# Spectral product of a fused FFT-convolution kernel: one inverse matmul instead of two, with an extra combine step on the other engines

## The chip, the cores and the metric

The kernel runs on one core of one Trainium2 chip. The metric is the device time of one execution in microseconds (us). Beside it stands the span of one profiled execution, from its first to its last instruction.

## The reference

What is computed is `x + L0(gn(x))`, and then the same with a second, spectral layer L1. Only L0 is touched by the change. Cut to what matters:

```python
q = _proj_heads(xn, Wq, bq)          # 8x8 patch convolutions, 2048 -> 16384 features
k = _proj_heads(xn, Wk, bk)
v = _proj_heads(xn, Wv, bv)
q_fft = jnp.fft.rfft2(_x_to_patch(q))          # per 8x8 patch, per head, per channel
k_fft = jnp.fft.rfft2(_x_to_patch(k))
out = jnp.fft.irfft2(q_fft * k_fft, s=(P, P))  # circular convolution of q and k
out = _ln(_patch_to_x(out), ln2_scale, ln2_bias)   # over the 32 channels d
y = _patch_conv(v * out, Wo, bo)
return y + x
```

There are 32 channels d, 8 heads, 64 pixels in a patch, and 128 patches ("tokens"). All arithmetic is float32.

## The kernel before

The large operands are the weights Wq, Wk, Wv and Wo: 32 channels of 4 MB each. They are streamed once, in loads of 1 MB, into a ring of four slots (`ring`). One *tile* is the weight block of one channel of one projection; it is worked through in 8 *subs* of 128x1024, two to a slot. For each sub three engines work one after another:

- ScalarE (ACT, `split`, line 356) rounds the sub to `w_hi`. It waits for the load, and for PE to be done with the sub eight places earlier, whose buffer it takes (`mm_done`).
- VectorE (DVE, `split`, line 641) makes `w_lo`, the rest that rounding left, and so frees the ring slot for the next load, which SP issues (line 287).
- TensorE (PE, `blocks`, lines 897 to 899) does six matmuls of 512 columns: for each of its two 512-wide blocks, x_hi by w_hi, x_hi by w_lo and x_lo by w_hi.

The kernel has four stages: a start (normalisation, splitting of x); the q/k stage, a loop over the 32 channels with one Wq tile and one Wk tile per pass (`qk` on every engine); the v/o stage, which alternates Wv and Wo tiles and accumulates the output; and an end that holds layer L1.

The order of the work of each engine is written out by hand. In the q/k stage the spectra of channel d-1 are worked on while the tiles of channel d pass, hung between the subs at fixed places (`if u == ...`). For channel e = d-1 the chain is this:

- ACT copies the finished sums out (`row_q`, `row_k`, line 395), PE turns them (`turn`, line 916), DVE adds the bias (`q_col`, `k_col`, line 648) into `col_buf`.
- PE multiplies by the forward DFT matrix `fwd`: `q_spectrum` (line 922) into one PSUM bank, `k_spectrum` (line 927, behind sub 5 of the Wq tile) into another. In each bank, rows 0 to 63 hold the real parts of the modes of two heads, rows 64 to 127 the imaginary parts. Modes that are their own mirror image have no imaginary part, and two of them share a pair of rows.
- ACT copies the q spectrum to `q_spec` (line 412), and with its halves exchanged to `q_swap` (lines 414 and 416), at three places: Wq tile subs 5 and 6, Wk tile sub 0.
- DVE multiplies the k spectrum by both: `product_re` behind sub 5 of the Wk tile (line 665) and `product_im` behind sub 6 (line 668).
- PE's `back` (lines 932 and 933), behind sub 1 of the Wk tile, applies one inverse matrix to each product and adds the two in PSUM.
- DVE takes the result out (`centre`, line 677), and sums of it and of its squares (ACT, line 400) are kept for the second layer norm.

Each engine runs its own list, and ACT and DVE run ahead of PE: when PE is at sub 5 of the Wq tile, ACT can be at sub 5 of the Wk tile, eight subs on. So the place "Wk tile sub 5" of DVE and "Wk tile sub 1" of PE are not the same moment: DVE's comes first.

The hand-over between the q/k stage and the v/o stage is written out singly: the tile `V_FIRST` (Wv of channel 0), then `v_tile(1)`, between whose subs DVE finishes the last channel, the mean and the variance (`mean_and_variance`, `deviation`), and the first normalised channel (`norm`, `times_v`, `o_low`), for which the first Wo tile waits.

Of the kernel before, what the change touches and what calls it, by code (L numbers as in the profile page):

```python
# [20 lines left out]
HEADS, DIM = 8, 32  # L21
# [19 lines left out]
QP = 4  # L41
NQ = SP16 // QP
K_AT = 24
SMALL = 3 * DIM * CH + 2 + 2 * DIM


def dft_constants():

    pi, pj = np.divmod(np.arange(PIX), P)
    eye = np.eye(128)  # L50
    batch = np.arange(TOK) // (GH * GW)
    batch_sum = (batch[:, None] == batch[None]) / (PIX * CG * GH * GW)

    own = [(u, v) for u in range(P) for v in range(P) if (-u % P, -v % P) == (u, v)]
    pair = [(u, v) for u in range(P) for v in range(P) if (u, v) < (-u % P, -v % P)]
    ang = lambda uv: 2 * np.pi * ((uv[0] * pi + uv[1] * pj) % P) / P
    fwd, inv_re, inv_im = (np.zeros((PIX, PIX)) for _ in range(3))
    half, singles = PIX // 2, len(own) // 2  # L60
    for i, uv in enumerate(own):
        r = i // singles * half + i % singles
        fwd[:, r] = np.cos(ang(uv))
        inv_re[r] = np.cos(ang(uv)) / PIX
    for i, uv in enumerate(pair):
        r = singles + i
        fwd[:, r], fwd[:, half + r] = np.cos(ang(uv)), -np.sin(ang(uv))
        inv_re[r], inv_re[half + r] = 2 * np.cos(ang(uv)) / PIX, -2 * np.cos(ang(uv)) / PIX
        inv_im[r] = inv_im[half + r] = -2 * np.sin(ang(uv)) / PIX

    def heads(a, pixels):
        b = np.zeros((HP, PIX, HP, PIX))
        for h in range(HP):
            b[h, :, h] = a
        by_pixel = lambda c: np.moveaxis(c, 0, 1).reshape(128, -1)
        by_mode = lambda c: np.moveaxis(c.reshape(HP, 2, half, -1), 0, 1).reshape(128, -1)
        rows, cols = (by_pixel, by_mode) if pixels == 0 else (by_mode, by_pixel)
        b = rows(b.reshape(HP, PIX, 128))
        return cols(np.ascontiguousarray(b.T).reshape(HP, PIX, 128)).T

    start = [heads(fwd, 0), heads(inv_re, 1), heads(inv_im, 1), eye, batch_sum]


    gh, gw = np.divmod(np.arange(PIX), P)
    grid = 2 * np.pi * (np.outer(gh, gh) + np.outer(gw, gw)) / P
    tw = 2 * np.pi * (np.outer(pi, gh) + np.outer(pj, gw)) / H
    fold = np.array([(a, b) for a in range(FOLD) for b in range(FOLD)])
    ph = 2 * np.pi * (np.outer(pi, fold[:, 0]) + np.outer(pj, fold[:, 1])) / P
    by_batch = lambda a: np.kron(np.eye(B), a)
    grid_fwd = np.concatenate([by_batch(np.cos(grid)), by_batch(-np.sin(grid))], 1)  # L90
    c1, s1 = np.cos(ph), np.sin(ph)
    two = lambda r, i: np.kron(np.eye(2), np.stack([r, i], -1).reshape(PIX, AB * 2))
    weight = np.where((np.tile(gw, B)[:, None] == 0) & (fold[:, 1] == 0)[None], 1.0, 2.0) / (H * W)

    inv = np.zeros((16, AB, 2, SG, 2, NQ, 16, QP))
    for o in range(16):
        for g in range(SG):
            for q in range(NQ):
                at = g * SP16 + q * QP
                c, s = c1[at:at + QP].T, s1[at:at + QP].T  # L100
                inv[o, :, 0, g, 0, q, o], inv[o, :, 1, g, 0, q, o] = c, -s
                inv[o, :, 0, g, 1, q, o], inv[o, :, 1, g, 1, q, o] = s, c
    end = [
        grid_fwd, np.tile(np.cos(tw), (2, 1)), np.tile(np.sin(tw), (2, 1)),
        two(c1, -s1), two(s1, c1),
        np.tile(np.cos(tw).T, (B, 1)), np.tile(np.sin(tw).T, (B, 1)),
        by_batch(np.cos(grid)), -by_batch(np.cos(grid)), -by_batch(np.sin(grid)),
        np.repeat(weight, 2, 1), inv.reshape(128, -1),
    ]
    return (np.ascontiguousarray(np.concatenate(start, 1).astype(np.float32)),  # L110
            np.concatenate(end, 1).astype(np.float32))
# [5 lines left out]
def program(nc, x, Wq, Wk, Wv, Wo, bo, modes, conv_b, small_const, start_const, end_const, out):  # L117
# [4 lines left out]
    with ctx:  # L122
# [21 lines left out]
        ring = sb("ring", [128, SLOTS, PIECE * 512])  # L144
        x_hi = sb("x_hi", [128, KC, TOK], f32r)
        x_lo = sb("x_lo", [128, KC, TOK], f32r)
        o_hi = sb("o_hi", [128, M], f32r)
        o_lo = nc.alloc_sbuf_tensor_at("o_lo", [128, M], f32r, offset=q_swap_at)
        resid = sb("resid", [128, FEAT])
        row_buf = sb("row_buf", [128, M])  # L150
# [3 lines left out]
        prod_im = sb("prod_im", [128, M])  # L154
        sum_y = sb("sum_y", [128, M])
        sum_sq = sb("sum_sq", [128, M])
        const = sb("const", [128, 5, 128])
        small = sb("small", [128, SMALL])
        bias_col = small[:, 0:3 * DIM * CH].rearrange("p (n d j) -> p n d j", n=3, d=DIM)
        ln1_col = small[:, 3 * DIM * CH:3 * DIM * CH + 2]  # L160
        ln2_row = small[:, 3 * DIM * CH + 2:].rearrange("p (n d) -> p n d", n=2)
        stat = sb("stat", [128, 256])
        bank = [ctx.enter_context(nc.psum_tensor(f"bank{i}", [128, 512], f32)) for i in range(8)]

        fwd, inv_re, inv_im, ident, batch_mean = (const[:, i, :] for i in range(5))
        Q_ACC, K_ACC, COL, Q_SPEC, K_SPEC, BACK, SQ = (0, 1, 2, 3, 4, 6, 7)
        Y0 = 4
        flat = ring[:, :, :].rearrange("p a b -> p (a b)")
# [77 lines left out]
        gn_ready, resid_ready = sem("gn_ready"), sem("resid_ready")  # L246
        row_ready, col_turned, col_ready = sem("row_ready"), sem("col_turned"), sem("col_ready")
        q_spec_mm, q_spec_ready, k_spec_mm = sem("q_spec_mm"), sem("q_spec_ready"), sem("k_spec_mm")
        prod_ready, back_mm, y_ready = sem("prod_ready"), sem("back_mm"), sem("y_ready")
        sq_ready, sums_ready = sem("sq_ready"), sem("sums_ready")  # L250
        v_row, v_col, v_bias = sem("v_row"), sem("v_col"), sem("v_bias")
        ln_centred, ln_scaled, ln_done, o_ready = sem("ln_centred"), sem("ln_scaled"), sem("ln_done"), sem("o_ready")
# [30 lines left out]
        def _(sp):  # L283
# [12 lines left out]

            for h in range(2):
                sp.dma_start(xt[:, h * FEAT // 2:(h + 1) * FEAT // 2], x[:, h * FEAT // 2:(h + 1) * FEAT // 2]).then_inc(x_in[h], 16)
            sp.dma_start(const[:, :, :], start_const.rearrange("p (a b) -> p a b", a=5)).then_inc(const_in, 16)
            qk(0)  # L300
            qk(1)
            with sp.Fori(2, DIM) as d:
# [42 lines left out]
        def _(act):  # L345
# [60 lines left out]
                row_out(2 * d + 1, K_ACC, subs_before((d + 1, 0)))  # L406

            def q_spectrum(d, part):
                if part == 0:
                    act.wait_ge(q_spec_mm, d + 1)  # L410
                    need(act, prod_ready, d)
                    s_.activation(q_spec[:, :], bank[Q_SPEC][:, :], ACT.Copy)
                if part == 1:
                    s_.activation(q_swap[0:64, :], bank[Q_SPEC][64:128, :], ACT.Copy)
                if part == 2:
                    s_.activation(q_swap[64:128, :], bank[Q_SPEC][0:64, :], ACT.Copy).then_inc(q_spec_ready, 1)

# [4 lines left out]
            def qk(d, before):  # L424
# [12 lines left out]
                for u in range(SUBS):  # L437
                    split((d, 1), u)
                    if before == 1:
                        resid_group(SUBS + u)  # L440
                    if u == 0 and before:
                        q_spectrum(d - 1, 2)
                    if u == 7:
                        row_q(d)
# [32 lines left out]
            for u in range(SUBS):  # L477
                split(v_tile(1), u)
                if u == 2:
                    squares(DIM - 1)  # L480
                if u == 3:
                    act.wait_ge(col_turned, 2 * DIM)
                    v_out(0, subs_before(v_tile(1)))
                if u == 4:
                    act.wait_ge(dve_step, DVE_VAR)
                    s_.activation(prod_im[:, :], sum_sq[:, :], ACT.Sqrt).then_inc(act_step, 1)
                if u == 5:
                    scale_ln(0)
            o_high(0, 0)

# [57 lines left out]
        def _(dve):  # L548
# [109 lines left out]
                dve.wait_ge(q_spec_mm, e + 1)  # L658
                with_bias(col_buf[:, :], 1, e).then_inc(col_ready, 1)

            def product_re(e):
                dve.wait_ge(k_spec_mm, e + 1)
                dve.wait_ge(q_spec_ready, e + 1)
                need(dve, back_mm, e)
                v.tensor_tensor(prod_re[:, :], bank[K_SPEC][:, :], q_spec[:, :], ALU.mult)

            def product_im(e):
                v.tensor_tensor(prod_im[:, :], bank[K_SPEC][:, :], q_swap[:, :], ALU.mult).then_inc(prod_ready, 1)

# [15 lines left out]
            def qk(d, before):  # L687
# [15 lines left out]
                for u in range(SUBS):  # L703
# [3 lines left out]
                    if u == 2 and before:  # L707
                        k_col(d - 1)
                    if u == 5 and before:
                        product_re(d - 1)  # L710
                    if u == 6 and before:
                        product_im(d - 1)

            for d in range(3):
                qk(d, d)
# [4 lines left out]
            for u in range(SUBS):  # L720
# [7 lines left out]
                    add_sq(last - 1)  # L728
                if u == 6:
                    k_col(last)  # L730
            product_re(last)
            product_im(last)


            def mean_and_variance():
# [32 lines left out]
            for u in range(SUBS):  # L768
                split(v_tile(1), u)
                if u == 2:  # L770
                    centre(last)
                    add_y(last)
                if u == 3:
                    mean_and_variance()
                if u == 4:
                    deviation()
                if u == 5:
                    norm(0)
                if u == 6:
                    times_v(0)  # L780
            o_low(0)

            def o_part(d):
# [84 lines left out]
        def _(pe):  # L868
# [60 lines left out]
            def back(e):  # L929
                pe.wait_ge(prod_ready, e + 1)  # L930
                need(pe, y_ready, e)
                t_.matmul(bank[BACK][:, :], inv_re, prod_re[:, :], start=True, stop=False)  # L932
                t_.matmul(bank[BACK][:, :], inv_im, prod_im[:, :], start=False, stop=True).then_inc(back_mm, 1)  # L933

            def qk(d, first=False):
                need(pe, row_ready, 2 * d - 1)
# [31 lines left out]
            for u in range(SUBS):  # L968
# [2 lines left out]
                    turn(2 * DIM - 1)  # L971
                if u == 4:
                    k_spectrum(DIM - 1)
                if u == 6:
                    back(DIM - 1)
            pe.wait_ge(col_ready, 2 * DIM)
            for u in range(SUBS):
# [169 lines left out]
```

## Time and profile before

| | us |
|---|---|
| median of three runs | 1760.9 (1757.22 to 1762.01) |
| the profiled execution, its own time | 1762.3 |
| its span | 1760.5 |
| PE busy in it | 1677.5 |
| DVE busy | 1521.1 |
| ACT busy | 1239.1 |

Busy time is that in which an engine had an instruction at work. The profile names a line of the kernel, an engine, the tile written and the tiles read, and, for idle time ahead of an instruction, what ended it. PEld is TensorE's loading of stationary operands, which runs beside its matmuls. A float32 matmul (the DFT ones) shows as two instructions; the "x2" in a row is one such product.

### The profile page before, as it was taken

To read this page: it belongs to the slowest core of one execution; us is meant where nothing else is said; L and a number is where in the kernel's file an instruction comes from. 1 tells how busy PE (TensorE), PEld (TensorE's weight loads), DVE (VectorE), ACT (ScalarE), POOL (GpSimd) and SP (SyncE) were. 2 spreads that over 40 slices of the span, in tenths; PEclk is the share of its full clock that TensorE was granted. 3 is DMA by queue.
4 is the path that set the end of the run, shared out by engine and by line. 5 is a ranking of instruction groups with operands and counts; after the bars stand their busy time and mean duration, and the time that the engine had idled before them with its cause. 6 is when DMAs were issued, how large, how long until landed. Compare 5 with 4: busy or idle time off the path is not lost.

```text
span 1760.5 us, 23926 instructions
## 1 busy us (share of the span) xinstructions
PE 1677.5 (95%) x7286; PEld 1310.9 (74%) x7286; DVE 1521.1 (86%) x1580; ACT 1239.1 (70%) x1384; POOL 18.8 (1%) x26
## 2 busy tenths in 40 slices
PE   2999999999999999999989999999999998999988
PEld 2777777777777777777757777777777776777676
DVE  7888888888888888888888999999999987998673
ACT  4877777777777777777656777777777767777521
POOL 0000000000000000000000000000000000000021
PEclk9999999999999999999989999999999998999889
DMA  4988888888888888888858999999999999999600
GB/s 188 362 319 313 332 313 314 326 321 310 322 325 313 317 331 310 315 328 313 307 193 328 358 351 352 356 358 352 356 360 355 359 334 360 353 346 352 245 1 25
DMA packets 75268, 544.51 MB, mean 309 GB/s; under 512 B 8370, under 2 KB 8499, under 8 KB 9396
## 3 DMA queue, kind: packets, MB, share of 16 engines
q1 hardware_dynamic: 74964, 543.02, 82.9%
q10 hardware_dynamic: 288, 1.28, 0.2%
q8 instruction: 9, 0.15, 0.0%
q14 instruction: 7, 0.06, 0.0%
HBM read 543.22 MB, written 1.05 MB: 309 GB/s over the span
## 4 chain that ended last, share of the span: by engine, by line
PE 58%; DMA 19%; DVE 11%; issue 6%; ACT 5%; DVEq 0%; POOL 0%; SPq 0%; ACTq 0%; POOLq 0%
PE bank L897 16%; PE bank L899 15%; PE bank L898 15%; DMA ring<-in_L_conv_Wo 9%; DMA ring<-in_L_conv_Wv 9%; DVE w_lo L641 7%; ACT w_hi L356 4%; PE bank L927 2%; PE bank L916 2%; PE bank L932 2%; PE bank L922 2%; PE bank L933 2%; PE bank L1064 1%; DVE prod_re L752 1%; DVE prod_im L648 1%
## 5 line engine op out<-in xcount | busy, mean ns | idle before, releaser
L641 DVE TENSOR_TENSOR w_lo<-ring,w_hi 128x1024 fp32r<-128x1024 f32 x1024 | 1212.8, 1221 | 159.3 <-ACT w_hi L356 152.8
L356 ACT ACTIVATE w_hi<-ring 128x1024 fp32r<-128x1024 f32 x1024 | 1049.8, 1054 | 374.0 <-PE bank L899 211.8
L897 PE MATMUL bank<-w_hi,x_hi 128*128 128x512 f32 x1536 | 650.8, 424 | 20.1 <-DVE w_lo L641 19.7
L899 PE MATMUL bank<-w_hi,x_lo 128*128 128x512 f32 x1536 | 603.7, 393 | 0.0
L898 PE MATMUL bank<-w_lo,x_hi 128*128 128x512 f32 x1536 | 603.4, 393 | 0.0
L897 PEld LDWEIGHTS bank<-w_hi,x_hi 128*128 128x128 f32 x1536 | 290.6, 189 | 110.7 <-DVE w_lo L641 45.4
L898 PEld LDWEIGHTS bank<-w_lo,x_hi 128*128 128x128 f32 x1536 | 291.0, 189 | 78.2 <-issue 23.0
L899 PEld LDWEIGHTS bank<-w_hi,x_lo 128*128 128x128 f32 x1536 | 290.3, 189 | 62.9
L897 PE MATMUL bank<-w_hi,o_hi 128*128 128x512 f32 x512 | 212.4, 415 | 13.5 <-DVE w_lo L641 12.7
L898 PE MATMUL bank<-w_lo,o_hi 128*128 128x512 f32 x512 | 202.0, 395 | 0.0
L899 PE MATMUL bank<-w_hi,o_lo 128*128 128x512 f32 x512 | 202.0, 394 | 0.0
L897 PEld LDWEIGHTS bank<-w_hi,o_hi 128*128 128x128 f32 x512 | 97.4, 190 | 59.1 <-DVE w_lo L641 36.3
L899 PEld LDWEIGHTS bank<-w_hi,o_lo 128*128 128x128 f32 x512 | 97.2, 190 | 21.7
L898 PEld LDWEIGHTS bank<-w_lo,o_hi 128*128 128x128 f32 x512 | 97.6, 191 | 17.7 <-issue 0.2
L648 DVE TENSOR_TENSOR col_buf<-bank,small 128x512 f32<-128x512 f32 x64 | 43.8, 684 | 1.1 <-PE bank L916 1.1
L395 ACT ACTIVATE row_buf<-bank 128x512 f32<-128x512 f32 x64 | 40.8, 637 | 0.8
L916 PE MATMUL bank<-const,row_buf 128*128 128x128 f32 x256 | 38.4, 273 | 2.0 <-ACT row_buf L395 2.0
L916 PEld LDWEIGHTS bank<-const,row_buf 128*128 128x128 f32 x256 | 31.7, 140 | 10.4 <-ACT row_buf L395 2.4
L927 PE MATMUL bank<-col_buf,const 128*128 128x512 f32 x64 | 32.7, 593 | 0.6 <-DVE col_buf L648 0.6
L922 PE MATMUL bank<-col_buf,const 128*128 128x512 f32 x64 | 32.8, 593 | 0.5 <-DVE col_buf L648 0.5
L933 PE MATMUL bank<-prod_im,const 128*128 128x512 f32 x64 | 32.7, 592 | 0.0
L932 PE MATMUL bank<-prod_re,const 128*128 128x512 f32 x64 | 32.6, 591 | 0.0
(139 smaller groups left out, 754.9 us busy)
## 6 DMA issues: line engine op xcount, KB each, us to landing
ring<-in_L_conv_Wq SPq DMA_DIRECT2D x128, 1024.0 KB, 4.8
ring<-in_L_conv_Wk SPq DMA_DIRECT2D x128, 1024.0 KB, 4.9
ring<-in_L_conv_Wv SPq DMA_DIRECT2D x128, 1024.0 KB, 7.2
ring<-in_L_conv_Wo SPq DMA_DIRECT2D x128, 1024.0 KB, 7.2
store<-in_L_conv_kernel SPq DMA_DIRECT2D x1, 2048.0 KB, 19.1
store<-in_end_const SPq DMA_DIRECT2D x1, 1556.0 KB
store<-in_x SPq DMA_DIRECT2D x2, 512.0 KB, 7.4
store<-in_L_conv_bo ACTq DMA_DIRECT2D x1, 1024.0 KB, 9.4
```

Of the source, the lines that this page charges most:

```text
L356: s_.activation(w_hi[:, u % SPLITS, :], ring[:, slot, bass.ts(u % 2, SUB * 512)], ACT.Copy).then_inc(hi_done, 1)
L395: s_.activation(to_chunks(row_buf), from_tile(acc), ACT.Copy).then_inc(row_ready, 1)
L641: v.tensor_tensor(w_lo[:, u % SPLITS, :], ring[:, u // 2, bass.ts(u % 2, SUB * 512)], w_hi[:, u % SPLITS, :].bitcast(f32), ALU.subtract).t ...
L648: return v.tensor_tensor(chunks(out_), chunks(bank[COL][:, :]), b.unsqueeze(2).to_broadcast([128, CH, TOK]), ALU.add)
L897: t_.matmul(acc, a_hi, hi, start=start, stop=False)
L898: t_.matmul(acc, a_hi, lo, start=False, stop=False)
L899: last = t_.matmul(acc, a_lo, hi, start=False, stop=stop)
L916: last = t_.transpose(bank[COL][:, bass.ts(j, 128)], row_buf[:, bass.ts(j, 128)], ident)
L922: t_.matmul(bank[Q_SPEC][:, :], fwd, col_buf[:, :], start=True, stop=True).then_inc(q_spec_mm, 1)
L927: t_.matmul(bank[K_SPEC][:, :], fwd, col_buf[:, :], start=True, stop=True).then_inc(k_spec_mm, 1)
L932: t_.matmul(bank[BACK][:, :], inv_re, prod_re[:, :], start=True, stop=False)
L933: t_.matmul(bank[BACK][:, :], inv_im, prod_im[:, :], start=False, stop=True).then_inc(back_mm, 1)
```

## The change

The self-mirrored modes are kept as half sums and half differences in their two rows, so that the same complex product rule holds for them and for the paired modes. The whole complex product is then finished ahead of the inverse matrix, and there is one inverse matmul. Four operands are prepared for this by ACT: `q_spec` now holds the real half twice (two half-height copies), `q_swap` the imaginary half twice, with the sign from a column `im_sign` on the upper copy, and `k_swap` is the k spectrum with its halves exchanged (two half-height copies, behind sub 5 of the Wk tile). DVE's product is now two multiplications and an addition that waits for them, all behind sub 5. At the hand-over, several steps move by one sub. The start constants shrink by one 128x128 matrix.

```diff
-        o_hi = sb("o_hi", [128, M], f32r)
+        k_swap_at = -(-nc.sbuf_base // 32) * 32
+        k_swap = sb("k_swap", [128, M])
+        o_hi = nc.alloc_sbuf_tensor_at("o_hi", [128, M], f32r, offset=k_swap_at)
-        const = sb("const", [128, 5, 128])
+        const = sb("const", [128, 4, 128])
...
             def q_spectrum(d, part):
+                q = bank[Q_SPEC]
                 if part == 0:
                     act.wait_ge(q_spec_mm, d + 1)
                     need(act, prod_ready, d)
-                    s_.activation(q_spec[:, :], bank[Q_SPEC][:, :], ACT.Copy)
+                    s_.activation(q_spec[0:64, :], q[0:64, :], ACT.Copy)
+                    s_.activation(q_spec[64:128, :], q[0:64, :], ACT.Copy)
                 if part == 1:
-                    s_.activation(q_swap[0:64, :], bank[Q_SPEC][64:128, :], ACT.Copy)
+                    s_.activation(q_swap[0:64, :], q[64:128, :], ACT.Copy, scale=im_sign[64:128, :])
                 if part == 2:
-                    s_.activation(q_swap[64:128, :], bank[Q_SPEC][0:64, :], ACT.Copy).then_inc(q_spec_ready, 1)
+                    s_.activation(q_swap[64:128, :], q[64:128, :], ACT.Copy).then_inc(q_spec_ready, 1)
+
+            def swap_k(e):
+                act.wait_ge(k_spec_mm, e + 1)
+                s_.activation(k_swap[0:64, :], bank[K_SPEC][64:128, :], ACT.Copy)
+                s_.activation(k_swap[64:128, :], bank[K_SPEC][0:64, :], ACT.Copy).then_inc(k_swapped, 1)
...
                     split((d, 1), u)
                     if before == 1:
                         resid_group(SUBS + u)
+                    if u == 5 and before:
+                        swap_k(d - 1)
...
             for u in range(SUBS):
                 split(v_tile(1), u)
                 if u == 2:
+                    swap_k(DIM - 1)
+                if u == 3:
                     squares(DIM - 1)
-                if u == 3:
+                if u == 4:
...
-            def product_re(e):
-                dve.wait_ge(k_spec_mm, e + 1)
+            def product(e):
                 dve.wait_ge(q_spec_ready, e + 1)
                 need(dve, back_mm, e)
+                dve.wait_ge(k_swapped, e + 1)
                 v.tensor_tensor(prod_re[:, :], bank[K_SPEC][:, :], q_spec[:, :], ALU.mult)
-
-            def product_im(e):
-                v.tensor_tensor(prod_im[:, :], bank[K_SPEC][:, :], q_swap[:, :], ALU.mult).then_inc(prod_ready, 1)
+                v.tensor_tensor(prod_im[:, :], k_swap[:, :], q_swap[:, :], ALU.mult).then_inc(cross_ready, 1)
+                dve.wait_ge(cross_ready, e + 1)
+                v.tensor_tensor(prod_re[:, :], prod_re[:, :], prod_im[:, :], ALU.add).then_inc(prod_ready, 1)
...
                     if u == 5 and before:
-                        product_re(d - 1)
-                    if u == 6 and before:
-                        product_im(d - 1)
+                        product(d - 1)
...
-            product_re(last)
-            product_im(last)
...
             for u in range(SUBS):
                 split(v_tile(1), u)
                 if u == 2:
+                    product(last)
+                if u == 3:
                     centre(last)
                     add_y(last)
-                if u == 3:
+                if u == 4:
                     mean_and_variance()
-                if u == 4:
+                if u == 5:
                     deviation()
-                if u == 5:
+                if u == 6:
                     norm(0)
-                if u == 6:
-                    times_v(0)
+            times_v(0)
             o_low(0)
...
-                t_.matmul(bank[BACK][:, :], inv_re, prod_re[:, :], start=True, stop=False)
-                t_.matmul(bank[BACK][:, :], inv_im, prod_im[:, :], start=False, stop=True).then_inc(back_mm, 1)
+                t_.matmul(bank[BACK][:, :], inv, prod_re[:, :], start=True, stop=True).then_inc(back_mm, 1)
...
-                if u == 6:
+                if u == 7:
                     back(DIM - 1)
```

## Rows read from the trace of the kernel before

**Rows 1.** Stretches: start:end, length, busy us of PE, PEld, DVE, ACT, POOL, clock, DMA.

```profile
55.00:81.30 26.30, 25.11 (x101) 19.36 (x102) 21.65 (x21) 24.81 (x39) 0.00 (x0) 0.94 0.95 366
...
521.95:548.23 26.28, 26.28 (x113) 20.33 (x112) 23.09 (x24) 19.75 (x22) 0.00 (x0) 1.00 0.85 320
...
945.14:1440.00 494.86, 484.91 (x2105) 382.86 (x2104) 458.46 (x441) 371.57 (x400) 0.00 (x0) 1.00 0.97 356
```

**Rows 2.** Who waited for whom, 107.6 to 890 us: total us, times, longest.

```profile
ACT w_hi L356 <- PE bank L899: 186.7, 291, 2.0
...
DVE w_lo L641 <- ACT w_hi L356: 96.1, 175, 4.3
```

**Rows 3.** Instruction groups, 100 to 860 us: busy, mean ns, idle ahead of it.

```profile
L897 PE MATMUL bank<-w_hi,x_hi 128*128 128x512 f32 x925 | 401.5, 434 | 0.0
```

**Rows 4.** Who waited for whom, 945 to 1440 us.

```profile
ACT w_hi L356 <- DMA ring<-in_L_conv_Wv: 78.1, 56, 3.2
```

**Rows 5.** PE in order of time in one pass: start, us, what.

```profile
521.95 1.02 PE L927 MATMUL bank<-col_buf,const 128*128 128x512 f32 x2
...
528.30 1.02 PE L932 MATMUL bank<-prod_re,const 128*128 128x512 f32 x2
529.15 1.02 PE L933 MATMUL bank<-prod_im,const 128*128 128x512 f32 x2
```

**Rows 6.** Line 932 over the run: ns min/median/max, first and last start.

```profile
L932 PE MATMUL bank<-prod_re,const x64: 590/591/592, 81.5 to 892.6; 128*128 128x512 f32 x64
```

**Rows 7.** DVE in order of time in one pass; in brackets idle before and releaser.

```profile
520.38 0.69 DVE L648 TENSOR_TENSOR col_buf<-bank,small 128x512 f32<-128x512 f32 x1
...
524.38 0.68 DVE L665 TENSOR_TENSOR prod_re<-bank,q_spec 128x512 f32<-128x512 f32 x1
525.49 1.23 DVE L641 TENSOR_TENSOR w_lo<-ring,w_hi 128x1024 fp32r<-128x1024 f32 x1 [0.43 <-ACT w_hi L356]
526.64 0.68 DVE L668 TENSOR_TENSOR prod_im<-bank,q_swap 128x512 f32<-128x512 f32 x1
...
532.69 1.23 DVE L641 TENSOR_TENSOR w_lo<-ring,w_hi 128x1024 fp32r<-128x1024 f32 x1 [1.28 <-ACT w_hi L356]
```

**Rows 8.** DVE in order of time at the hand-over.

```profile
889.57 0.69 DVE L665 TENSOR_TENSOR prod_re<-bank,q_spec 128x512 f32<-128x512 f32 x1 [1.03 <-PE bank L927]
...
898.37 0.69 DVE L738 TENSOR_TENSOR prod_im<-sum_y 128x512 f32<-128x512 f32 x1
899.09 0.69 DVE L739 SCALAR_TENSOR_TENSOR sum_sq<-prod_im,sum_sq 128x512 f32<-128x512 f32 x1
```

**Rows 9.** ACT groups over the whole run: busy us, mean ns, idle ahead.

```profile
L460 ACT ACTIVATE q_spec<-prod_re,small 128x512 f32<-128x512 f32 x32 | 25.6, 801 | 9.1 <-DVE prod_re L754 9.1
...
L466 ACT ACTIVATE o_hi<-col_buf 128x512 fp32r<-128x512 f32 x32 | 19.7, 617 | 12.4 <-PE bank L899 10.6 <-DVE col_buf L762 1.7
...
L414 ACT ACTIVATE q_swap<-bank 64x512 f32<-64x512 f32 x32 | 19.1, 596 | 0.8
```

**Rows 10.** ACT in order of time in one pass.

```profile
512.12 1.06 ACT L356 ACTIVATE w_hi<-ring 128x1024 fp32r<-128x1024 f32 x1 [0.71 <-PE bank L899]
...
522.15 1.06 ACT L356 ACTIVATE w_hi<-ring 128x1024 fp32r<-128x1024 f32 x1 [0.30 <-PE bank L899]
524.40 1.06 ACT L356 ACTIVATE w_hi<-ring 128x1024 fp32r<-128x1024 f32 x1 [1.20 <-PE bank L899]
```

**Rows 11.** PE in order of time at the hand-over.

```profile
888.51 1.02 PE L927 MATMUL bank<-col_buf,const 128*128 128x512 f32 x2
...
892.14 1.02 PE L932 MATMUL bank<-prod_re,const 128*128 128x512 f32 x2
...
909.65 0.79 PE L897 MATMUL bank<-w_hi,x_hi 128*128 128x512 f32 x1 [5.48 <-DVE w_lo L641]
...
922.28 0.80 PE L897 MATMUL bank<-w_hi,o_hi 128*128 128x512 f32 x1
```

**Rows 12.** PE in order of time in the first pass with spectra.

```profile
75.09 1.13 PE L927 MATMUL bank<-col_buf,const 128*128 128x512 f32 x2 [0.65 <-DVE col_buf L648]
```

More of the change, by code:

```diff
@@ L43 @@
 K_AT = 24
-SMALL = 3 * DIM * CH + 2 + 2 * DIM
+SMALL = 3 * DIM * CH + 2 + 2 * DIM + 1
 def dft_constants():
@@ L58, in dft_constants @@
     ang = lambda uv: 2 * np.pi * ((uv[0] * pi + uv[1] * pj) % P) / P
-    fwd, inv_re, inv_im = (np.zeros((PIX, PIX)) for _ in range(3))
+    fwd, inv = (np.zeros((PIX, PIX)) for _ in range(2))
     half, singles = PIX // 2, len(own) // 2
[L61 to L64, printed above, removed]
+    for i, (a, b) in enumerate(zip(own[:singles], own[singles:])):
+        both, diff = np.cos(ang(a)) + np.cos(ang(b)), np.cos(ang(a)) - np.cos(ang(b))
+        fwd[:, i], fwd[:, half + i] = both / 2, diff / 2
+        inv[i], inv[half + i] = both / PIX, diff / PIX
     for i, uv in enumerate(pair):
@@ L67, in dft_constants @@
         fwd[:, r], fwd[:, half + r] = np.cos(ang(uv)), -np.sin(ang(uv))
-        inv_re[r], inv_re[half + r] = 2 * np.cos(ang(uv)) / PIX, -2 * np.cos(ang(uv)) / PIX
-        inv_im[r] = inv_im[half + r] = -2 * np.sin(ang(uv)) / PIX
+        inv[r], inv[half + r] = 2 * np.cos(ang(uv)) / PIX, -2 * np.sin(ang(uv)) / PIX
     def heads(a, pixels):
@@ L79, in heads @@
         return cols(np.ascontiguousarray(b.T).reshape(HP, PIX, 128)).T
-    start = [heads(fwd, 0), heads(inv_re, 1), heads(inv_im, 1), eye, batch_sum]
+    start = [heads(fwd, 0), heads(inv, 1), eye, batch_sum]
     gh, gw = np.divmod(np.arange(PIX), P)
@@ L160, in program @@
         ln1_col = small[:, 3 * DIM * CH:3 * DIM * CH + 2]
-        ln2_row = small[:, 3 * DIM * CH + 2:].rearrange("p (n d) -> p n d", n=2)
+        ln2_row = small[:, 3 * DIM * CH + 2:SMALL - 1].rearrange("p (n d) -> p n d", n=2)
+        im_sign = small[:, SMALL - 1:SMALL]
         stat = sb("stat", [128, 256])
         bank = [ctx.enter_context(nc.psum_tensor(f"bank{i}", [128, 512], f32)) for i in range(8)]
-        fwd, inv_re, inv_im, ident, batch_mean = (const[:, i, :] for i in range(5))
+        fwd, inv, ident, batch_mean = (const[:, i, :] for i in range(4))
         Q_ACC, K_ACC, COL, Q_SPEC, K_SPEC, BACK, SQ = (0, 1, 2, 3, 4, 6, 7)
@@ L248, in program @@
         q_spec_mm, q_spec_ready, k_spec_mm = sem("q_spec_mm"), sem("q_spec_ready"), sem("k_spec_mm")
-        prod_ready, back_mm, y_ready = sem("prod_ready"), sem("back_mm"), sem("y_ready")
+        k_swapped, cross_ready, prod_ready = sem("k_swapped"), sem("cross_ready"), sem("prod_ready")
+        back_mm, y_ready = sem("back_mm"), sem("y_ready")
         sq_ready, sums_ready = sem("sq_ready"), sem("sums_ready")
@@ L298, in _ @@
                 sp.dma_start(xt[:, h * FEAT // 2:(h + 1) * FEAT // 2], x[:, h * FEAT // 2:(h + 1) * FEAT // 2]).then_inc(x_in[h], 16)
-            sp.dma_start(const[:, :, :], start_const.rearrange("p (a b) -> p a b", a=5)).then_inc(const_in, 16)
+            sp.dma_start(const[:, :, :], start_const.rearrange("p (a b) -> p a b", a=4)).then_inc(const_in, 16)
             qk(0)
@@ L770, in _ @@
                 if u == 2:
+                    product(last)
+                if u == 3:
                     centre(last)
                     add_y(last)
-                if u == 3:
+                if u == 4:
                     mean_and_variance()
-                if u == 4:
+                if u == 5:
                     deviation()
-                if u == 5:
+                if u == 6:
                     norm(0)
-                if u == 6:
-                    times_v(0)
+            times_v(0)
             o_low(0)
@@ L1131 @@
         [np.tile(arrays[f"L0_conv_ln1_{n}"], 4)[:, None] for n in ("scale", "bias")] +
-        [np.tile(arrays[f"L0_conv_ln2_{n}"], (128, 1)) for n in ("scale", "bias")], 1))
+        [np.tile(arrays[f"L0_conv_ln2_{n}"], (128, 1)) for n in ("scale", "bias")] +
+        [np.where(np.arange(128) % (PIX // 2) < 2, 1, -1).astype(np.float32)[:, None]], 1))
     conv_b = np.tile(np.repeat(arrays["L1_conv_conv_b"], QP), NQ)
```

## The prediction

> **What bounds the kernel now.** I read the page first, then the busy time by stretches, to see whether the stages have different limits. They have. In one pass of the q/k stage, 26.28 us, PE is busy for all of it, DVE for 23.09 and ACT for 19.75; in the v/o stage PE is busy for 98% and the DMA engines for 97%, at 356 GB/s [rows 1]. Busy shares alone don't say who waits for whom, so I read the waits next. In the q/k stage ACT waits 186.7 us for PE to give back buffers, DVE waits 96.1 us for ACT [rows 2], and PE's first matmul of each block has no idle time ahead of it in 760 us [rows 3]. That is a chain held back from its end: PE sets the pace, and the other two stop because their eight buffers are full. In the v/o stage the longest wait is ACT's for the weights to land, 78.1 us on one of the two matrices in 495 us [rows 4]: there the DMA sets the pace, and the change moves none of its bytes. So the change is priced as PE time in the q/k stage, provided that the work it gives to ACT and DVE still lies in their idle time.
>
> **What it removes.** Per channel one inverse product. In the order of PE's work the first of the two begins at 528.30 and the second at 529.15 [rows 5]: one product holds PE for 0.85 us (the durations of the records overlap, so the distance of the starts is the price). There are 32 of them, two records to each, from 81.5 to 892.6 us [rows 6]: 26.15 us apart on average over 31 steps, the length of a pass. Of these, 30 lie in passes that PE bounds (30 x 0.85 = 25.5 us), one in the first pass with spectra, one at the hand-over; those two are worked out on their own.
>
> **What it adds to DVE.** The two multiplications stay. The addition behind them waits for the second; the nearest row is a pair in which one instruction also waits for the one ahead, whose starts lie 0.72 us apart [rows 8]. DVE's pass becomes 23.09 + 0.72 = 23.81 us of work, in a pass of 26.28 - 0.85 = 25.43 us: 1.6 us stay free, if its waits can move. Without that cover it costs 0.72 us a pass, 22 us in all (a rival below); with it nothing. I take nothing, because DVE's present gaps are ones that ACT's wait for PE passes on [rows 2].
>
> **What it adds to ACT.** A half-height copy takes 596 ns, as much as a full one, 617 [rows 9]. The q spectrum needs four in place of three, and `swap_k` two more: 3 x 0.6 = 1.8 us. The upper `q_swap` copy gets its sign from a column; the layer-norm scaling with two such columns takes 801 ns [rows 9], so one is (801 - 617) / 2 = 0.09 us. ACT's pass becomes 19.75 + 1.9 = 21.6 of 25.43 us. What matters is where it stands:
> - The extra `q_spec` copy, 0.6 us, comes ahead of a split that now waits 0.71 us for PE [rows 10]. It fits.
> - `swap_k` stands behind the split that begins at 522.15 and ends at 523.21; the next begins at 524.40, after 1.20 us of waiting for PE [rows 10]. The k spectrum that it waits for begins on PE at 521.95 [rows 5], and at the hand-over, where DVE waited for just this, it could be read 1.06 us after its start (888.51 to 889.57) [rows 8, 11]. So the copies start at 523.2 and end near 524.4: 1.2 us in a hole of 1.20. The ACT splits queued behind it, and with them DVE and PE, are not delayed.
> - The 0.09 us moves `k_col` back. It ends at 521.07 [rows 7], and PE takes its result at 521.95 [rows 5]: 0.88 us less 0.09, still early.
>
> **The new wait.** DVE's product now waits for `k_swapped`, with the splits of Wk subs 6 and 7 queued behind it. DVE reaches this point at 524.38 [rows 7], the copies end near 524.4: no wait to speak of. All three instructions then take 0.68 + 0.69 + 0.72 = 2.1 us, to 526.5; before, the second product ended at 527.32, since a split lay in between [rows 7]. PE wants the result at 528.30 [rows 5]. The slack grows from 1.0 to 1.8 us. The split of sub 6 moves from 525.49 to 526.5; this is late next, and the gap of 1.28 us ahead of the split at 532.69 [rows 7] makes it up. PE uses that sub eight subs after it gave ACT the buffer, 8 x 1.37 = 11 us, of which ACT and DVE take 1.06 and 1.23, so it does not feel it.
>
> **First pass with spectra, hand-over, constants.** From 55 to 81 us ACT is busy 24.81 of 26.30 us [rows 1], and PE waits 0.65 us at the k spectrum [rows 12]. The 0.7 us more of q copies make it wait as much longer, so of the 0.85 us I count 0.2 (bounds 0 and 0.85). At the hand-over the last product moves behind three more splits (1.15 us each, from 525.49 to 526.64 [rows 7]). DVE is free at 888.54, 1.03 us before the product now [rows 8]; with 0.7 us of later q copies, 3.45 us of splits and 2.1 us of product it is done at 894.8. PE begins the inverse product at 892.14 now, and after one more sub would begin at 893.5 [rows 11] (a sub is 1.37 us: four of them and one product lie between 521.95 and 528.30 [rows 5]): a new wait of 1.3 us or more. Then DVE, which made PE wait 5.48 us there [rows 11], has the addition more and the 1.03 us gap less. The first Wo matmul, at 922.28 now [rows 11], comes between 3 us earlier (the new order lets loads and splits for `v_tile(1)` go ahead of the statistics) and 3 us later (1.3 + 0.7 + 0.72), relative to the start of the hand-over. I take 0, that is, not even the 0.85 us of the product. One constant matrix less is 64 KB of 320 in a load at the start, the new sign column adds 4 bytes a row: 0 taken, bounds -0.2 and 0.
>
> **The sum.** The profiled execution took 1762.3 us, its span is 1760.5; the median of the runs is 1760.9, so the sum may stand 1.4 us above a median. 1762.3 - 25.5 - 0.2 + 0 = 1736.6, and by the median 1735.2. I say **1736**.
>
> **A rule that speaks against it.** In the row PE is busy 26.28 of 26.28 us, its weight loads 20.33 (77%), DVE 23.09 (88%) [rows 1]. The Trainium skill's "Perfetto Trace Analysis", section "Identifying the Most-Contended Engine", holds that matmul busy time is no measure of TensorE's headroom, that its weight-load share is, and that for VectorE the busy share is a fair one. By that, DVE at 88% would be the engine nearest its limit, and the sum would be the slower rival's below; the waits are why I don't follow it.
>
> **The rivals.**
> - *DVE becomes the bound* (slower). Place: each of 31 passes, from the product on. If DVE's 3.2 us of gaps a pass (26.28 - 23.09) are hand-over times between ACT and DVE that stay, its pass is 26.28 + 0.72 = 27.0 us, and PE waits: 1762 + 31 x 0.72 = 1784.6. It decides once more than 25.43 - 23.81 = 1.6 us of the gaps stay; slower than before from 2.5 us on. For it: DVE is at 88%. Against: the gaps trace back to PE, and PE waits for nobody [rows 2, 3].
> - *Half the gain goes into a side chain.* The k spectrum waits for `k_col`, with 0.8 us of slack, or the product for `k_swapped`; if PE then stands 0.43 us in each pass, the time is 1762.3 - 30 x 0.43 = 1749. For it: ACT's hole is filled to the last tenth. Against: what follows has 1.8 us of slack.
> - *The loads become the bound* (nothing changes). The pass moves 8 loads of 1 MB at 320 GB/s [rows 1]; if that were the most, PE would only wait instead: 1761. Against: 356 GB/s over 495 us and 366 in an early pass [rows 1]; the shorter pass needs 320 x 26.28 / 25.43 = 331.
>
> **How the numbers follow.** Full gain 0.76; half gain 0.10; no change 0.07; slower 0.07. A difference under 0.3% (5 us) can't be told from none. Full gain by itself spans the hand-over's 3 us either way, the first pass and the 1.4 us to the median: 1731 to 1741. Its low end is 1736.6 - 3 - 0.65 - 1.4, its high end 1736.6 + 3 + 0.2 and a microsecond for the reading of the starts. The range reaches from a microsecond below that up to the half gain: 1730 to 1750, which leaves out the last two cases. Faster 0.86, same 0.07, slower 0.07.
>
> **What would show it.** Line 932's starts should lie 25.3 to 25.5 us apart, with no idle time of PE ahead of the inverse product, of the spectra or of the first matmul of a block. `swap_k` should start at once behind its split, and the split after it should hardly wait. DVE's gaps should shrink from 3.2 to about 1.6 us a pass and still name ACT, and ACT's name PE. At the hand-over PE should stand 1 to 2 us ahead of the last inverse product. The prediction is wrong if PE waits in each pass for `prod_re`, `col_buf` or `w_lo`, if ACT waits for the ring in the q/k stage, or if the v/o stage gets longer by what the q/k stage gained.

## The result and the profile after

The changed kernel takes 1733.07 us (median of four runs, 1731.18 to 1737.07) against 1761.45 us for the kernel before (median of four, 1757.22 to 1768.24): 28.4 us less, a ratio of 0.9838, 95% interval [0.9801, 0.9875]. In two later comparisons the same pair gave 0.9859 [0.9834, 0.9883] and 0.9864 [0.9846, 0.9883], that is 24.3 and 24.6 us. Forecast were 1736 us and, for the profiled execution, a gain of 25.7 us.

First the stretches, as in [rows 1]: two passes of the q/k stage and the middle of the v/o stage (start:end, length, busy us of PE, PEld, DVE, ACT, POOL, clock, DMA share, GB/s).

```profile
508.43:533.87 25.44, 25.44 (x111) 19.93 (x110) 23.62 (x25) 21.61 (x25) 0.00 (x0) 1.00 0.88 325
533.87:559.31 25.44, 25.44 (x111) 19.93 (x110) 23.57 (x25) 21.63 (x25) 0.00 (x0) 1.00 0.88 330
...
920.00:1410.00 490.00, 481.95 (x2105) 383.28 (x2104) 455.82 (x441) 371.50 (x400) 0.00 (x0) 1.00 0.96 359
```

A pass lasts 25.44 us, 0.84 less than before, and PE still works all of it. DVE has more to do in less time (23.6 us; 1.8 us are left of 3.2), ACT too (21.6 us). The v/o stage looks as it did. Then the waits, as in [rows 2], from 107.6 to 870 us (total us, times, longest):

```profile
ACT w_hi L359 <- PE bank L910: 100.1, 232, 1.2
DVE w_lo L655 <- ACT w_hi L359: 54.6, 116, 5.0
...
PE bank L943 <- DVE prod_re L682: 1.0, 1, 1.0
...
ACT w_hi L359 <- DMA ring<-in_L_conv_Wq: 0.5, 1, 0.5
```

The chain is still held back from PE: ACT's wait for it fell from 186.7 to 100.1 us, DVE's for ACT from 96.1 to 54.6. PE itself waits once, at the last channel, and ACT waits once for a load of Wq. DVE in one pass, in order of time (start, us; brackets: idle before, releaser), answers to [rows 7]:

```profile
507.09 0.68 DVE L662 TENSOR_TENSOR col_buf<-bank,small 128x512 f32<-128x512 f32 x1
507.69 3.48 DVE L655 TENSOR_TENSOR w_lo<-ring,w_hi 128x1024 fp32r<-128x1024 f32 x3
511.10 0.68 DVE L679 TENSOR_TENSOR prod_re<-bank,q_spec 128x512 f32<-128x512 f32 x1
511.70 0.68 DVE L680 TENSOR_TENSOR prod_im<-k_swap,q_swap 128x512 f32<-128x512 f32 x1
512.41 0.69 DVE L682 TENSOR_TENSOR prod_re<-prod_re,prod_im 128x512 f32<-128x512 f32 x1
513.02 4.62 DVE L655 TENSOR_TENSOR w_lo<-ring,w_hi 128x1024 fp32r<-128x1024 f32 x4
517.56 0.68 DVE L691 TENSOR_TENSOR store<-bank,store 128x512 f32 x1
518.32 1.23 DVE L655 TENSOR_TENSOR w_lo<-ring,w_hi 128x1024 fp32r<-128x1024 f32 x1
```

The product starts right behind its split and ends at 513.10. Four splits then follow without a gap, and the gaps of 0.43 us ahead of a split and of 1.28 us behind `centre` [rows 7] are gone: the added sum and the shorter pass used them up. ACT in the same pass answers to [rows 10]:

```profile
508.63 1.06 ACT L359 ACTIVATE w_hi<-ring 128x1024 fp32r<-128x1024 f32 x1 [0.30 <-PE bank L910]
509.59 0.58 ACT L425 ACTIVATE k_swap<-bank 64x512 f32<-64x512 f32 x1
510.18 0.59 ACT L426 ACTIVATE k_swap<-bank 64x512 f32<-64x512 f32 x1
510.88 1.06 ACT L359 ACTIVATE w_hi<-ring 128x1024 fp32r<-128x1024 f32 x1
```

The two copies fill the hole of 1.20 us to its end: the next split begins 2.25 us after the one before it (508.63 to 510.88), as it did without them (522.15 to 524.40, [rows 10]). And PE, as in [rows 5]:

```profile
508.43 1.02 PE L938 MATMUL bank<-col_buf,const 128*128 128x512 f32 x2
...
514.55 0.39 PE L910 MATMUL bank<-w_hi,x_lo 128*128 128x512 f32 x1
514.78 1.02 PE L943 MATMUL bank<-prod_re,const 128*128 128x512 f32 x2
```

One inverse product in place of two, 1.68 us after its operand was finished (513.10 to 514.78). The k spectrum at 508.43 has its `col_buf` 0.66 us ahead (507.09 + 0.68). In the first pass with spectra, as in [rows 12]:

```profile
75.64 1.13 PE L938 MATMUL bank<-col_buf,const 128*128 128x512 f32 x2 [1.45 <-DVE col_buf L662]
```

Last the hand-over, as in [rows 11]:

```profile
863.23 1.02 PE L938 MATMUL bank<-col_buf,const 128*128 128x512 f32 x2
...
869.33 1.12 PE L943 MATMUL bank<-prod_re,const 128*128 128x512 f32 x2 [0.95 <-DVE prod_re L682]
...
885.98 0.80 PE L908 MATMUL bank<-w_hi,x_hi 128*128 128x512 f32 x1 [5.04 <-DVE w_lo L655]
...
887.42 0.63 PE L908 MATMUL bank<-w_hi,x_hi 128*128 128x512 f32 x1
887.85 0.63 PE L909 MATMUL bank<-w_lo,x_hi 128*128 128x512 f32 x1
...
890.36 0.80 PE L908 MATMUL bank<-w_hi,x_hi 128*128 128x512 f32 x1 [1.45 <-DVE w_lo L655]
...
893.08 4.59 PE L1003 MATMUL bank<-resid,const 128*128 128x512 f32 x8
897.11 0.79 PE L908 MATMUL bank<-w_hi,o_hi 128*128 128x512 f32 x1
...
898.21 0.39 PE L908 MATMUL bank<-w_hi,o_hi 128*128 128x512 f32 x1
898.43 0.39 PE L909 MATMUL bank<-w_lo,o_hi 128*128 128x512 f32 x1
```

The stretch as a whole:

```profile
863.23:897.50 34.27, 25.30 (x84) 16.98 (x82) 29.83 (x35) 15.47 (x21) 0.00 (x0) 0.85 0.50 182
```

From the last k spectrum to the first Wo matmul it is 33.88 us, against 33.77 before [rows 11]: in this trace the hand-over neither gained nor lost.

### The profile page after: what moved, and what is told of

The parts are those of the page before. It is cut to its first block, busy times and chain, and to the rows that moved or that the text cites. A ratio compares the mean times of both kernels' runs of the same rounds, so it can differ in the third digit from the quotient of the medians.

```text
span 1729.4 us, 23926 instructions
## 1 busy us (share of the span) xinstructions
PE 1647.7 (95%) x7222; PEld 1297.9 (75%) x7222; DVE 1535.1 (89%) x1612; ACT 1300.2 (75%) x1480; POOL 18.8 (1%) x26
## 3 DMA queue, kind: packets, MB, share of 16 engines
q10 hardware_dynamic: 288, 1.28, 0.2%
## 4 chain that ended last, share of the span: by engine, by line
PE 63%; DMA 14%; DVE 11%; issue 6%; ACT 5%; DVEq 0%; POOL 0%; ACTq 0%; SPq 0%; POOLq 0%
PE bank L908 18%; PE bank L910 17%; PE bank L909 17%; DVE w_lo L655 7%; DMA ring<-in_L_conv_Wo 7%; DMA ring<-in_L_conv_Wv 6%; ACT w_hi L359 4%; PE bank L943 2%; PE bank L938 2%; PE bank L933 2%; PE bank L927 2%; PE bank L1074 1%; DVE prod_im L662 1%; PE bank L1031 1%; PE bank L1100 1%
## 5 line engine op out<-in xcount | busy, mean ns | idle before, releaser
L472 ACT ACTIVATE q_spec<-prod_re,small 128x512 f32<-128x512 f32 x32 | 25.6, 799 | 9.1 <-DVE prod_re L764 9.1
```

The costliest lines, as they stand in the source:

```text
L472: s_.activation(q_spec[:, :], prod_re[:, :], ACT.Identity, scale=ln2_row[:, 0, bass.ds(d, 1)], bias=ln2_row[:, 1, bass.ds(d, 1)]).then_inc ...
```

## The experiments

The theory: the whole gain is PE's time for the inverse products that are no longer done, since the work added to ACT and DVE lies in their gaps. The rivals: DVE's gaps don't shrink, so that it becomes the bound; the exchange of the k spectrum, or another side chain, makes PE wait; the loads become the bound; the hand-over or the v/o stage has a part in the gain. Four kernels undo or isolate parts, four load the two engines until the cover runs out, two repeat a comparison.

**e1, the old amount of work on PE.** The one inverse product is issued twice onto the same result.

```diff
+                t_.matmul(bank[BACK][:, :], inv, prod_re[:, :], start=True, stop=True)
                 t_.matmul(bank[BACK][:, :], inv, prod_re[:, :], start=True, stop=True).then_inc(back_mm, 1)
```

> The changed kernel with its one inverse matmul issued twice onto the same result, so that PE has the old amount of work and ACT and DVE the new amount. If the whole gain is PE's time for one product in each pass: passes of 26.28 us as before the change, and 1733 + 31 x 0.85 = 1759 us. If the gain came from the order of the steps on DVE and ACT, or from the hand-over: it stays near 1733, below 1742.

Measured: 1762.35 us, ratio to the kernel before 1.001 [0.9991, 1.0029]. One pass of it (columns as above):

```profile
508.43:534.71 26.28, 26.28 (x114) 20.32 (x113) 23.59 (x25) 21.63 (x26) 0.00 (x0) 1.00 0.87 320
```

The pass is 26.28 us again, to the hundredth that of [rows 1], with the new work of DVE and ACT in it. The gain is gone with the one product, so the product is the gain; that the rest of the change has one of its own isn't seen, within the interval of -1.6 to +5.1 us.

**e2, the new amount on PE in the old kernel.** It leaves out the second inverse product, so its output lacks that part.

```diff
-                t_.matmul(bank[BACK][:, :], inv_re, prod_re[:, :], start=True, stop=False)
-                t_.matmul(bank[BACK][:, :], inv_im, prod_im[:, :], start=False, stop=True).then_inc(back_mm, 1)
+                t_.matmul(bank[BACK][:, :], inv_re, prod_re[:, :], start=True, stop=True).then_inc(back_mm, 1)
```

> The kernel before with its second inverse matmul left out (the output lacks that part), all else as it was: PE has the new amount of work, ACT and DVE the old amount, and the hand-over the old order. If ACT's three added copies and DVE's added sum are covered: passes of 25.43 us, as in the changed kernel. The hand-over and v/o stage then decide the rest: 1735 to 1737 if the new hand-over is worth some us, 1733 if not. If the added work costs something in the changed kernel, this one is faster than it by that, under 1731.

Measured: 1737.38 us, 0.987 [0.9844, 0.9896]; the changed kernel on the same chip 1735.69, 0.9859 [0.9834, 0.9883]. Without any of the added copies and sums the old kernel is no faster than the changed one. The added work is covered: closer than the two totals can, the q/k stages in the table below say so (787.7 us here, 787.6 to 788.1 in the changed kernel). The total is 0.4 us above the 1735 to 1737 expected if the new hand-over is worth something, but the 1.7 us between the two kernels are inside both intervals, so that worth isn't shown.

**e0 and e9, the changed kernel again.**

> The changed kernel once more, for runs on the same chip and a second trace: 1733 us. If the 5 us by which its v/o stage came out shorter in the first trace belong to the new hand-over, they are there again, and in every kernel with that hand-over; if they are scatter of the loads, they are not.

> The changed kernel a third time, for that comparison and for one more length of its v/o stage: 1733 to 1736 us, and a v/o stage between 737 and 743 us, as in its two traces so far.

Measured: 1735.69 us (ratio 0.9859) and 1734.89 us (0.9864). The traces, cut into stages by the starts of records of three lines (k spectrum, from its first record to its last; the first matmul of the residual; the first bias matmul near the end), in us:

| kernel | q/k: k spectra, first to last | hand-over to the residual | v/o, to the bias | profiled execution |
|---|---|---|---|---|
| before | 813.8 | 30.3 | 741.9 | 1762.3 |
| changed | 788.1 | 29.4 | 737.1 | 1731.2 |
| changed, e0 | 787.9 | 29.5 | 743.0 | 1739.7 |
| changed, e9 | 787.6 | 29.5 | 740.3 | 1734.6 |
| e1, two inverse products | 814.0 | 30.3 | 746.1 | 1767.6 |
| e2, old with one | 787.7 | 29.8 | 739.5 | 1734.4 |

The q/k stage repeats to half a microsecond and holds the gain: 25.7 to 26.2 us. The v/o stage of one and the same kernel goes from 737.1 to 743.0 us. The three traces were not taken on one chip, but the whole times of e0, all on one, spread as far (1734.31 to 1739.66 us). The first trace of the changed kernel was 31 us shorter than that of before, and the 5 us beyond the q/k stage lie there; they don't come back.

**e3 and e8, all splits first at the hand-over.** In the changed kernel, PE waits 5.04 and 1.45 us at the hand-over for splits that stand, on DVE, behind the inverse deviation and the first normalised channel. Here they stand ahead of them:

```diff
# ScalarE, tile v_tile(1)
-                if u == 5:
-                    act.wait_ge(dve_step, DVE_VAR)
-                    s_.activation(prod_im[:, :], sum_sq[:, :], ACT.Sqrt).then_inc(act_step, 1)
-                if u == 6:
-                    scale_ln(0)
+            act.wait_ge(dve_step, DVE_VAR)
+            s_.activation(prod_im[:, :], sum_sq[:, :], ACT.Sqrt).then_inc(act_step, 1)
+            scale_ln(0)
             o_high(0, 0)
...
# VectorE
-                if u == 5:
-                    deviation()
-                if u == 6:
-                    norm(0)
+            deviation()
+            norm(0)
             times_v(0)
```

> The changed kernel with all splits of the tile at the hand-over ahead of the square root, the inverse deviation and the first normalised channel. PE's waits of 5.0 and 1.5 us there should shrink to one wait at the first Wo tile, and two ring slots come free some 6 us earlier. If the start of the v/o stage sets its end: 2 to 5 us faster than the changed kernel, 1728 to 1731. If the rate of the loads alone sets it: within 1 us of it. Slower by 1 to 2 us if the first Wo tile waits longer for its first channel.

> The order with all splits first at the hand-over, once more beside the changed kernel on one chip. If the 4 us between them are real: 1731 against 1735, with ranges that hardly overlap. If they are scatter: within 1.5 us of each other.

Measured: 1731.64 us (1729.36 to 1733.40) beside 1735.69 (1734.31 to 1739.66), and on another chip 1732.33 (1728.74 to 1734.01) beside 1734.89 (1733.40 to 1736.78). It is faster than the changed kernel both times, by 4.1 and 2.6 us between medians; the second lies between the two outcomes that were set down for it. The first pair's ranges don't overlap, the second's barely do. From the single runs, the means differ by 4.7 +- 2.3 and 3.6 +- 3.0 us (95%), so the gain is clear of the noise, its size is not. PE at the hand-over of e3:

```profile
869.82 1.13 PE L939 MATMUL bank<-prod_re,const 128*128 128x512 f32 x2 [0.95 <-DVE prod_re L680]
879.31 0.50 PE L904 MATMUL bank<-w_hi,x_hi 128*128 128x512 f32 x1 [1.55 <-DVE w_lo L653]
893.53 0.77 PE L904 MATMUL bank<-w_hi,o_hi 128*128 128x512 f32 x1 [5.94 <-DVE w_lo L653]
```

The residual's matmuls start 9.5 us earlier (19.9 us after the last k spectrum, against 29.4), then PE waits 5.94 us for the first Wo tile. That tile's first matmul comes 23.71 us after the last inverse product, against 27.78 in the changed kernel: 4.07 us earlier. The trace of e8 has the same 23.71 us. So the start of the v/o stage does count for its end, by something near what the first Wo tile gains; with a v/o stage that scatters by 6 us, one trace each can't say how near.

**e4 and e5, more work on DVE.** One or three idle additions behind the product in each pass:

```diff
+        spare = sem("spare")
...
                 v.tensor_tensor(prod_re[:, :], prod_re[:, :], prod_im[:, :], ALU.add).then_inc(prod_ready, 1)
+                for i in range(3):        # e5; range(1) in e4
+                    v.tensor_tensor(bank[5][:, :], sum_y[:, :], sum_sq[:, :], ALU.add).then_inc(spare, 1)
+                    dve.wait_ge(spare, 3 * e + i + 1)
```

> The changed kernel with one idle 128x512 addition more on DVE in each pass, behind the product, which waits for itself (0.72 us). If DVE's 1.8 us of gaps a pass are passed on from PE and can shrink: no change against the changed kernel, 1733 to 1737, and gaps of about 1.1 us. If they are hand-over times that stay: 31 x 0.72 = 22 us slower, 1757.

> The same with three such additions, 2.16 us a pass. DVE's work is then 23.6 + 2.16 = 25.8 us against PE's 25.44. If the gaps can shrink to nothing: 0.3 us a pass, 10 us slower, 1745. If about half a us of them stays: 25 us slower, 1760. If they all stay: 31 x 2.16 = 67 us slower, 1800.

Measured: e4 1737.93 us, 0.9878 [0.9843, 0.9913]; e5 1762.06 us, 1.0021 [1.0001, 1.0042]. With one addition the q/k stage is 789.1 us, 1 us more than in the changed kernel, where 22 were to come if the gaps stayed. That 1 us falls in the first two passes with spectra (26.36 and 25.90 us between k spectra, against 25.64 and 25.55); from the third on a pass is 25.44 us as before, with 24.02 us of DVE work in it. The gaps of 1.4 us that this leaves are more than the 1.1 expected, and the median is 0.9 us above its range. With three additions the stage is 816.1 us, 28 us more: 6.4 of them in the first three passes (29.38, 27.22 and 26.42 us), then 0.8 a pass, at about 26.25 us. The work was estimated to exceed PE's pass by 0.3 us only, so about 0.5 us of gaps were not used, as in the middle case of the expectation. DVE's waits for ACT that are left, 19.4 us in 29 passes, are 0.67 a pass. The waits of e5, 107.6 to 860 us, name the place where PE stands:

```profile
PEld bank L937 <- DVE col_buf L663: 29.8, 29, 2.0
...
DVE w_lo L656 <- ACT w_hi L360: 19.4, 56, 0.5
...
PE bank L937 <- DVE col_buf L663: 17.5, 29, 1.6
```

PE stands at the q spectrum (line 937 there) once in each of 29 passes, for the bias that DVE adds (`q_col`). This kernel is what the slower rival describes, DVE as the bound, and it needs more DVE work than the change brought: 0.72 us more a pass is not enough, 2.16 us is.

**e6 and e7, more work on ACT ahead of the exchange.** Two or four idle half-height copies in `swap_k`:

```diff
+        spare = sem("spare")
...
                 act.wait_ge(k_spec_mm, e + 1)
+                for i in range(4):        # e7; range(2) in e6
+                    s_.activation(bank[5][0:64, :], bank[K_SPEC][64:128, :], ACT.Copy).then_inc(spare, 1)
+                    act.wait_ge(spare, 4 * e + i + 1)
                 s_.activation(k_swap[0:64, :], bank[K_SPEC][64:128, :], ACT.Copy)
```

> The changed kernel with two idle half-height copies more on ACT in each pass, ahead of the k spectrum's exchange, so that k_swapped comes 1.25 us later. PE has 1.7 us of slack at the inverse product: no wait of PE, and DVE's 1.25 us of waiting fit into its 1.8 us of gaps. Time 1733 to 1738. If the exchange is where the gain is at risk: PE waits there in each pass, up to 31 x 1.25 = 39 us, 1773.

> The same with four, k_swapped 2.5 us later. The slack of 1.7 us is gone: PE waits at least 0.8 us a pass for prod_re, 25 us slower, 1760. DVE's pass would be 23.6 + 2.5 = 26.1 us, which gives 20 us, 1755, if its wait comes on top of all its work. If the slack is larger than it looks: under 1745.

Measured: e6 1735.14 us, 0.985 [0.9816, 0.9884]; e7 1762.94 us, 1.0015 [0.9992, 1.0037]. The waits of e6 and of e7, 107.6 to 860 us:

```profile
DVE prod_re L683 <- ACT k_swap L430: 28.2, 29, 1.0
```

```profile
DVE prod_re L683 <- ACT k_swap L430: 62.1, 29, 2.2
PEld bank L947 <- DVE prod_re L686: 25.7, 29, 0.9
...
PE bank L947 <- DVE prod_re L686: 13.5, 29, 0.5
```

In e6 DVE waits 1.0 us in each of 29 passes for the exchange, and PE does not notice: those passes stay at 25.44 us, and only the first with spectra is longer, by 1.2 us. In e7 it waits 2.1 us, and PE in turn for the product: a pass is 26.23 us, 0.8 more. The cover of the new wait is thus between 1.0 and 2.1 us; 1.7 was read from the trace.

## Why the prediction was right, and which steps missed

- *What bounds the kernel.* PE in the q/k stage, shown by e1 and e2: add PE's product and the time is back, take it from the old kernel and the time goes. A ranking of DVE's busy share (88%) against the weight loads' (77%) [rows 1] said otherwise, and the waits [rows 2] were right. The section that the prediction sets against itself there, "Identifying the Most-Contended Engine" of the Trainium skill's "Perfetto Trace Analysis", names MFU (the matmul work done, as a share of the peak) beside the weight loads; the prediction left MFU out and nobody worked it out here, so what missed is the ranking by weight loads alone.
- *The price of a product, 0.85 us from the distance of two starts.* The pass went from 26.28 to 25.44 us, 0.84 less. Between the first and the last k spectrum, where 31 products lie, three traces are 25.7 to 26.2 us shorter, and 31 x 0.84 is 26.0. This stretch begins behind the first pass's wait, so it isn't what the term 25.5 + 0.2 = 25.7 us stands for. Counted from the start of the span, the last k spectrum comes 25.2, 24.4 and 25.4 us earlier (its last record at 888.9 us, then at 863.7, 864.5 and 863.5): 0.3 to 1.3 us less than the term, which is within the scatter of the start (see the first pass below).
- *Work added to DVE and ACT at nothing.* Shown by e2: the kernel without it is no faster. DVE's gaps were to shrink to 1.6 us and came out at 1.8, because the added sum made DVE busy for 0.5 us more a pass and not for 0.72 (23.6 us in place of the 23.81 worked out).
- *`swap_k` in ACT's hole of 1.20 us.* It starts 0.10 us ahead of the end of its split's record (509.59 against 508.63 + 1.06) and the next split does not wait.
- *The slack of the new wait.* 1.8 us were worked out, 1.68 are in the trace, and e6 and e7 bracket it.
- *The k spectrum's slack, 0.88 less 0.09 us.* It is 0.66 us: a little more was lost than the sign column's 0.09. (That copy did get longer by just this: 687 ns in place of 596.) Why the other 0.13 us went was not followed up. When DVE's cover runs out, in e5, it is the q spectrum, not the k spectrum, that waits; the half-gain rival had named the wrong one of the two.
- *First pass with spectra.* PE's wait at the k spectrum was to grow from 0.65 by 0.7 us, to 1.35; it is 1.45 in the first trace of the changed kernel and 1.43 in e9, but 0.62 in e0, and e2, with the old copies on ACT, has no wait there at all. The first k spectrum itself comes anywhere from 74.9 to 77.8 us in the traces. So that the copies lengthen this wait isn't shown, the agreement of the first trace is in part luck, and the 0.2 us counted for this pass can't be tested.
- *The hand-over at 0.* It came out at 0.1 us (33.2 to 33.9 us in three traces of the changed kernel, for 33.77 before), but from other parts. The wait ahead of the last inverse product is 0.95 us, where 1.3 or more were expected. The residual's matmuls begin 0.9 us earlier in the stretch (table), and then they take 4.59 us, where the kernel before needed 3.60: the 0.9 us are lost again. What stands behind this is PE's clock, whose granted mean from 863.23 to 897.50 is 0.85 of full speed: matmuls after the 5.04 us of waiting lie 0.43 us apart (887.42 to 887.85), at the lower level of 1.2 GHz, and those behind the first Wo matmul 0.22 (898.21 to 898.43), at 2.4 GHz. The kernel before has the low level too, a granted 0.50 from 909.65 to 919.20, behind its 5.48 us of waiting [rows 11], but 1.00 over the residual, from 919.20 to 922.28; in the changed kernel the 0.50 lasts from 885.98 to 893.08 and the residual gets 0.75, to 897.11. The prediction had no term for the clock: that its 0 came out is in part luck.
- *The rivals.* DVE becomes the bound with three additions more (e5), not with one (e4); half a gain would have shown in passes of 25.87 us, and they take 25.44; the loads kept up, at 325 and 330 GB/s in the two passes shown, with one wait of 0.5 us for Wq.
- *The sum.* 1736.6 us for a trace of 1731.2: the 5 us lie in the v/o stage, whose scatter (737 to 743 us for one kernel) the sum had only as the 1.4 us between profile and median. The range held it; the repeated runs, 1734.9 and 1735.7 us, lie on the 1735.2 that was worked out for a median.

## What to carry to other kernels

Ask of each engine's gaps who causes them: here most of them traced back to PE's buffers, so in all but the first passes work on the others was free up to a measurable amount (1 addition of 0.72 us on DVE, 2 copies on ACT) and dear at 3 and 4; where in between the limit lies was not run. Price a matmul by the distance of successive starts, not by the duration in its record (0.85 us against two records of 0.59). And look at stages apart: a total with a part that scatters by 6 us tells a gain of 26 us well, but only the stage that repeats to half a microsecond shows where it comes from.

## What was not expected of the hardware

The v/o stage, in which the loads set the pace, differs by up to 6 us between traces of the same kernel, while the stage that PE bounds repeats to 0.5 us in 788. And an earlier start of that stage is worth less than it looks: the residual's matmuls came 9.5 us earlier in e3, the first Wo tile 4.07 us, and the kernel ended 4.1 us earlier (2.6 in e8).
